# A first expert product with the weights standing in the array and 384 tokens running through

**Trace summary.** One profiled execution on the slowest core, in us unless ns is written; L12 is line 12 of the kernel. 1 busy time (PEld: TensorE's weight loads), 2 busy tenths in 40 slices (PEclk: granted clock), 3 DMA queues, 4 the chain that ended last, 5 costly groups with the idle time before them and its releaser, 6 DMA issues.

```text
span 583.9 us, 8699 instructions
## 1 busy us (share of the span) xinstructions
PE 490.5 (84%) x2647; PEld 347.8 (60%) x2647; DVE 485.3 (83%) x929; ACT 304.9 (52%) x601; POOL 186.9 (32%) x208
## 2 busy tenths in 40 slices
PE   7679878788787886967586698599999999999995
PEld 6444434343343433433132266599999999999994
DVE  2549999999999999999999863869888787877872
ACT  1657587485874758758762374233334334433431
POOL 0324454345444444454574831012111111111100
PEclk9897999989999899998556577889999999999996
DMA  8145290843908346094563100000000000000000
GB/s 303 67 111 154 72 255 11 190 129 84 243 13 204 110 110 155 16 225 128 124 142 102 48 1 0 2 7 8 7 7 14 7 7 13 7 7 7 13 7 13
DMA packets 17450, 45.58 MB, mean 78 GB/s; under 512 B 2801, under 2 KB 6993, under 8 KB 17431
## 3 DMA queue, kind: packets, MB, share of 16 engines
q1 hardware_dynamic: 16503, 45.03, 29.0%
q10 hardware_dynamic: 928, 0.33, 0.2%
HBM read 41.76 MB, written 3.59 MB: 78 GB/s over the span
## 4 chain that ended last, share of the span: by engine, by line
PE 43%; issue 28%; DVE 19%; POOL 6%; ACT 2%; DVEq 1%; POOLq 0%; ACTq 0%
PE psum L558 24%; PE psum L586 6%; DVE v L987 6%; DVE ch L1019 5%; DVE h L1007 3%; POOL vsum L823 3%; PE psum L569 3%; PE psum L334 2%; POOL u L861 1%; POOL xsum L852 1%; PE psum L371 1%; ACT hn L618 1%; PE psum L448 1%; PE psum L497 1%; PE psum L438 1%
## 5 line engine op out<-in xcount | busy, mean ns | idle before, releaser
L823 POOL TENSOR_TENSOR vsum<-v 128x888 f32<-128x888 f32 x63 | 108.0, 1714 | 138.7 <-DVE h L1007 129.6
L1007 DVE TENSOR_TENSOR_SCAN h<-abar,vsum 128x888 f32<-128x888 f32 x64 | 141.9, 2217 | 6.2
L618 ACT ACTIVATE abar<-abar,decay_bias 128x288 f32<-128x288 f32 x186 | 86.0, 526 | 58.4 <-DMA abar<-lnd_rows 58.3
L371 PE MATMUL psum<-u,spread 32*128 32x288 f32 x384 | 53.9, 496 | 42.3 <-DVE v L987 37.2
L618 ACT ACTIVATE h<-psum 128x576 f32<-128x576 f32 x54 | 35.0, 648 | 68.7 <-PE psum L558 68.7
L987 DVE TENSOR_TENSOR v<-psum,b_rows 128x864 f32<-128x864 f32 x64 | 66.2, 1034 | 3.3 <-PE psum L371 3.3
L1019 DVE TENSOR_TENSOR ch<-h,psum 128x864 f32<-128x864 f32 x64 | 66.7, 1042 | 1.2 <-PE psum L388 0.8
L371 PEld LDWEIGHTS psum<-u,spread 32*128 32x128 f32 x384 | 21.6, 200 | 75.9 <-DVE v L987 71.6
L334 PE MATMUL psum<-patch_sb,w_tok_sb 128*128 128x296 f32 x192 | 60.7, 442 | 0.0
L618 ACT ACTIVATE sg<-xg 128x288 f32<-128x288 f32 x54 | 24.0, 444 | 62.5 <-DVE xg L1211 62.5
L412 PE MATMUL psum<-ch,gather 128*32 128x288 f32 x384 | 48.6, 458 | 8.5 <-DVE ch L1019 8.5
(11 more groups left out here) (204 smaller groups left out, 843.0 us busy)
## 6 DMA issues: line engine op xcount, KB each, us to landing
abar<-lnd_rows SPq DMA_DIRECT2D x62, 444.0 KB, 8.6
patch_sb<-in_patches_dram SPq DMA_DIRECT2D x7, 888.0 KB, 12.3
lnd_rows<-lnd SPq DMA_DIRECT2D x48, 37.0 KB
out_dram<-ot SPq DMA_DIRECT2D x18, 96.0 KB, 1.6
raw_low<-in_w_low_dram SPq DMA_DIRECT2D x2, 576.0 KB
raw_tail<-in_w_tail_dram SPq DMA_DIRECT2D x2, 576.0 KB
patch_sb<-in_patches_dram SPq DMA_DIRECT2D x2, 444.0 KB, 4.9
w_tok_sb<-in_w_tok_dram SPq DMA_DIRECT2D x2, 384.0 KB, 4.0
```

What stands on the lines that cost most here:

```text
L371: mm = nc.tensor.matmul(images(bank(i, 128, W))[:, :, 1:], spread[rows, q, :], images(u[rows, par, k * W:(k + 1) * W])[:, :, 1:], start=Tr ...
L618: i = nc.scalar.activation(out, in_, f, **kw)
L823: nc.gpsimd.tensor_tensor(vsum[:, m % 2], v[:, m % 2, 0:3 * W], v[:, m % 2, 1:3 * W + 1], ALU.add).then_inc(s_vs, 1)
L1007: V.tensor_tensor_scan(f3(h[:, :, :]), f3(abar[:, m % AB]), vsum[:, m % 2], 0.0, ALU.mult, ALU.add).then_inc(s_h, 1)
```

**Old kernel.**

| what | value |
|---|---|
| median of three runs | 587.25 us |
| profiled execution, time / span | 585.66 / 583.9 us |
| PE busy, share of the span | 490.5 us, 84% |
| DVE busy | 485.3 us, 83% |
| ACT / POOL busy | 304.9 / 186.9 us |
| PE busy in 385 to 540 us (155 us) | 155 us, granted clock 1.00 |
| PE busy in 362 to 385 us (23 us) | 16.17 us, granted clock 0.84 |
| DVE busy in 385 to 540 us | 127.3 us |
| first expert product starts | 359.53 us |
| small routing steps of DVE for the first six tiles | 368.90 to 374.16 us |
| last second product starts / last normalisation starts | 574.88 / 581.19 us |

**Task.**

```python
def expert_ffn(x, W1, B1, W3, B3, W2, B2):
    h1 = jnp.einsum('td,edh->teh', x, W1) + B1        # h = 2 * 96
    h3 = jnp.einsum('td,edh->teh', x, W3) + B3
    g = swiglu(h1 * h3)    # xg = min(even, 7), xl = clip(odd, -7, 7); xg * sigmoid(1.702 * xg) * (xl + 1)
    return jnp.einsum('tei,eid->ted', g, W2) + B2
w, idx = gate(xt, gate_w, gate_b)                      # two of eight experts for each token
combine = jnp.einsum('tk,tke->te', w, jax.nn.one_hot(idx, E, dtype=w.dtype))
routed = jnp.einsum('ted,te->td', expert_ffn(xt, ...), combine)
out = routed + shared_ffn(xt, Ws1, Bs1, Ws3, Bs3, Ws2, Bs2)
h = _layernorm(h + out)
```

**Change tried.** The weights stand in the array, the tokens run through: a block is three tiles (384 tokens), and a chunk is 128 hidden channels, or 96 in the last. The nine experts of 96 channels become seven chunks: experts 0 to 6 have partitions 0 to 95 of a chunk each, and experts 7 and 8 are cut into 32 channels on partitions 96 to 127 of chunks 0 to 2 and 3 to 5. A unit is the product for the even or odd channels of a chunk (W1 in one bank, W3 in the next): eight products of 128 rows, and two of 64 rows for the rest of the tail's weights, in rows 0 to 63 and 64 to 127 of the array. Units use six banks in three slots. Biases are added by ScalarE and VectorE from `bias_sb`. Transposes of g, their copies and the staging of tokens by GpSimd are gone. The shares are transposed to rows (`combine_turned`), stored to DRAM and spread over partitions by DMA; GpSimd multiplies g by them. Second weights are loaded in pieces to their new partitions.

```diff
+BLOCK, SUBW = 3, 32
+BLOCKS, BW = TILES // BLOCK, BLOCK * 128
+KROWS = [128] * (CH - 1) + [HID]
+OROWS = [128] * (CH - 1) + [HID + NE]
+TURNS = {(0, 4): ((0, 6),), (1, 4): ((6, 14), (14, 18))}
...
-                for i, (a, w) in enumerate(((sh_hi, w_hi), (sh_hi, w_lo), (sh_lo, w_hi), (sh_tail, wt_hi),
-                                            (sh_rest, wt_lo))):
-                    for e in range(GRP):
-                        mm = nc.tensor.matmul(psum[:, b0 + e, 0:4 * HID], a[:, par, :], w[:, q * GRP + e, :],
-                                              start=(i == 0), stop=(i == 4))
+            def hidden(b, c, own):
+                slot, owner = SLOTS[b, c, own]
+                free_slot(owner)
+                cols, n = slice(b * BW, (b + 1) * BW), KROWS[c]
+                for role, bank_of in ((own, 2 * slot), (2 + own, 2 * slot + 1)):
+                    for i, (w, x) in enumerate(((w_hi, h_hi), (w_lo, h_hi), (w_hi, h_lo), (wt_hi, h_tail))):
+                        nc.tensor.matmul(psum[0:n, bank_of, 0:BW], w[:, c, role, 0:n], x[:, cols],
+                                         start=(i == 0), stop=False)
+                for first, bank_of in ((0, 2 * slot), (D1, 2 * slot + 1)):
+                    rows = slice(first, first + D1)
+                    mm = nc.tensor.matmul(psum[0:n, bank_of, 0:BW], wt_lo[rows, c, own, 0:n], tail_hi[rows, cols],
+                                          start=False, stop=True, tile_position=(first, 0))
                 mm.then_inc(s_hid, 1)
...
+            for b in range(BLOCKS):
+                for c in range(CH):
+                    for own in range(2):
+                        hidden(b, c, own)
+                    for first, last in TURNS.get((b, c), ()):
+                        combine_turned(first, last)
...
+                    if b and c % 2:
+                        residual((b - 1) * BLOCK + c // 2)
+                        experts_out((b - 1) * BLOCK + c // 2, 0, CH)
+            tail = range(TILES - BLOCK, TILES)
+            for t in tail:
+                residual(t)
+                experts_out(t, 0, CH - 1)
+            for t in tail:
+                experts_out(t, CH - 1, CH)
...
+            def own_h3(b, c, own):
+                k, n = (b * CH + c) * 2 + own, KROWS[c]
+                act.wait_ge(s_hid, k + 1)
+                fn(h3[0:n, k % 3, :], psum[0:n, 2 * SLOTS[b, c, own][0] + 1, 0:BW], ACT.Identity, s_h3,
+                   bias=bias_sb[0:n, c, 2 + own:3 + own])
...
+            def shared_out(b, c):
+                k, n, par = b * CH + c, KROWS[c], b % 2
+                pool.wait_ge(s_g1, k + 1)
+                if c == 0:
+                    pool.wait_ge(s_share[par], 48 * (b // 2 + 1))
+                part = share[par][0:n, c, :] if c < CH - 1 else share_end[:, par, :]
+                nc.gpsimd.tensor_tensor(g[0:n, par, c, :], g[0:n, par, c, :], part, ALU.mult).then_inc(s_g, 1)
...
+            def product(b, c, own):
+                k, n = (b * CH + c) * 2 + own, KROWS[c]
                 dve.wait_ge(s_h3, k + 1)
+                V.scalar_tensor_tensor(out=prod[0:n, own, :], in0=psum[0:n, 2 * SLOTS[b, c, own][0], 0:BW],
+                                       scalar=bias_sb[0:n, c, own:own + 1], in1=h3[0:n, k % 3, :],
+                                       op0=ALU.add, op1=ALU.mult).then_inc(s_prod, 1)
...
+            def chunk(b, c):
+                product(b, c, 0)
+                even_clipped(b, c)
+                if c:
+                    unshared(b, c - 1)
+                elif b:
+                    unshared(b - 1, CH - 1)
+                if b and c in (3, 5):
+                    out_scaled((b - 1) * BLOCK + (c - 3) // 2)
+                if b >= 2 and c == 0:
+                    out_scaled((b - 2) * BLOCK + 2)
+                product(b, c, 1)
+                odd_clipped(b, c)
+                if b and c in (2, 4, 6):
+                    out_stats((b - 1) * BLOCK + (c - 2) // 2)
...
+            for b in range(BLOCKS):
+                for c in range(CH):
+                    chunk(b, c)
+                    if (b, c) == (0, 0):
+                        probabilities()
+                    if (b, c) == (0, 1):
+                        group_ranks(ahead)
+                        masked(ahead)
+                    if (b, c) == (0, 2):
+                        pick(ahead, 0)
+                    if (b, c) == (0, 3):
+                        pick(ahead, 1)
+                        combined(ahead)
...
+            for t in range(TILES - BLOCK, TILES):
+                out_stats(t)
+                out_scaled(t)
```

More of the change, by code:

```diff
@@ L48, with unit_slots @@
 BY_PE = 2
-PIECES = 2 * GRP
+PARTS = 3
+PIECES = PARTS * GRP
+def unit_slots():
+    table, owner, n, units, turns = {}, [None] * 3, 0, 0, 0
+    for b in range(BLOCKS):
+        for c in range(CH):
+            for own in range(2):
+                table[b, c, own] = (n % 3, owner[n % 3])
+                owner[n % 3] = ("unit", units)
+                n, units = n + 1, units + 1
+            for first, last in TURNS.get((b, c), ()):
+                table[first] = (n % 3, owner[n % 3], turns)
+                owner[n % 3] = ("turn", turns)
+                n, turns = n + 1, turns + 1
+    return table
+SLOTS = unit_slots()
 V_ALOW, V_AHIGH, V_BDT, V_RMS, V_D, V_TB, V_BIAS, V_TAIL, V_N = 0, 16, 24, 26, 28, 30, 32, 33, 34
@@ L184, in vit_tower @@
         logits = sb("logits", [EXPERTS, TOKENS])
[L185 to L198, removed]
+        comb = sb("comb", T8)
+        comb_rows = sb("comb_rows", [NE, TOKENS])
+        h3 = sb("h3", [128, 3, BW])
+        prod = sb("prod", [128, 2, BW])
+        xg = sb("xg", [128, 2, BW])
+        xl = sb("xl", [128, BW])
+        sg = sb("sg", [128, 2, BW])
+        xa = sb("xa", [128, 2, BW])
+        g = sb("g", [128, 2, CH, BW])
+        share_end = sb("share_end", [HID, 2, BW])
+        share = [t.rearrange("p (c n) -> p c n", n=BW) for t in (res_low, res_high)]
         o6 = sb("o6", [128, 6])
@@ L236, in vit_tower, with w2_parts @@
         s_gl, s_gs, s_gx, s_comb = sem("gate_logits"), sem("gate_step"), sem("gate_exp"), sem("combine_ready")
[L237 to L240, removed]
+        s_hid, s_h3, s_prod = sem("hidden_ready"), sem("h3_copied"), sem("prod_ready")
+        s_clip, s_sig, s_xl, s_xa = sem("clipped"), sem("sigmoid_ready"), sem("xl_ready"), sem("xa_ready")
+        s_g1, s_g, s_op = sem("unshared_g_ready"), sem("g_ready"), sem("out_product")
+        s_turn, s_rowc, s_rowd = sem("combine_turned"), sem("combine_rows_copied"), sem("combine_rows_out")
+        s_share = [sem("shares_in0"), sem("shares_in1")]
+        s_grow = [sem("g_rows_in0"), sem("g_rows_in1")]
+        s_ostat, s_orstd, s_ot = sem("out_stat"), sem("out_rstd"), sem("out_tile")
+        s_out = [sem("out_stored0"), sem("out_stored1")]
         block = ctx.enter_context(nc.Block())
         N_CONSTS, N_W1, N_W2 = 3, 4, 3
+        def w2_parts():
+            parts = []
+            for e in range(CH):
+                at, end = e * HID, (e + 1) * HID
+                while at < end:
+                    n = min(end, (at // 128 + 1) * 128) - at
+                    parts.append((at - e * HID, e, at, n))
+                    at += n
+            for e in range(CH, NE):
+                for k in range(GRP):
+                    parts.append((HID, (e - CH) * GRP + k, e * HID + k * SUBW, SUBW))
+            return parts + [(HID, CH - 1, NE * HID, NE)]
+        W2_PARTS = w2_parts()
         @block.sync
@@ L306, in _ @@
             raw_weights(2)
-            sp.wait_ge(s_res, CREDIT + OCTS * 2)
[L308 to L313, removed]
+            for e in range(NE):
+                row = w13_rest[e // GRP, D1:D1 + 1, e % GRP, :]
+                if e < CH:
+                    sp.dma_start(bias_sb[0:HID, e, :], row.rearrange("o (r i) -> i (o r)", i=HID),
+                                 allow_slow_non_contiguous=True).then_inc(s_bias_in, 16)
+                else:
+                    for k in range(GRP):
+                        sp.dma_start(bias_sb[HID:128, (e - CH) * GRP + k, :],
+                                     row.rearrange("o (r s i) -> s i (o r)", s=GRP, i=SUBW)[k],
+                                     allow_slow_non_contiguous=True).then_inc(s_bias_in, 16)
@@ new lines, in _, with rows_to_dram, shares @@
+            sp.wait_ge(s_res, CREDIT + OCTS * 2)
+            for dst, c, first, n in W2_PARTS:
+                p = first % 128
+                sp.dma_start(w2_sb[dst:dst + n, c, :], w2[p:p + n, first // 128, :]).then_inc(s_w2b, 16)
+            def rows_to_dram(first, last):
+                own = slice(first * 128, last * 128)
+                sp.dma_start(comb_dram[:, own], comb_rows[:, own]).then_inc(s_rowd, 16)
+            def shares(b):
+                par, own = b % 2, slice(b * BW, (b + 1) * BW)
+                if b >= 2:
+                    sp.wait_ge(s_g, (b - 1) * CH)
```

(204 more changed lines are left out.)

204 lines of the change are left out of this document (83 added, 121 removed).

**Estimate beforehand.** TensorE was taken to bound the kernel from 359.5 us: block 0 to 390, five more blocks of 30 us to 540, 16 for the end, 556 in the span, 559 in time, plus 3 for waits: 562 us, range 553 to 575.

**After the run.** The kernel now needs 1.1% more time.

The changed kernel takes 593.89 us (median of four runs, 592.99 to 594.63) against 587.12 us before in the same comparison: a ratio of 1.0106, 95% interval 1.0066 to 1.0146. It is slower, by about 7 us. The profiled execution took 593.94 us, its span is 592.1 us.

The account below looks back on a forecast made before the run.

Parts of the forecast that it names:

- what had been added for waits and around the span: At block ends 3 us added for waits; around the span, 556 us in the span became 559 in time.
- 1.6 us for a unit: Expert stage on TensorE: eight whole products and two overlapping 64-row halves take 1.6 us, 22.4 us for 14 units.
- the scan's 32-row products: Trace before: 384 products of 32 rows, 496 ns each, in 53.9 us busy, taken to show that separate row groups overlap.
- A block of three tiles: Expert stage: 14 units and the second products with residual take 30 us per block instead of 33.9.
- second product with residual: Expert stage on TensorE: these stay as they were, about 7.4 us per block.
- VectorE's pace: Expert stage: VectorE at 24 us a block stays behind TensorE, except block 0, about 30 us with 8 to 9 of routing.
- The turns of g: Expert stage on TensorE: the seven transposes of g per tile go.
- the 6.83 us wait: First tiles of the expert stage: the wait of 6.83 us before is mostly replaced by work.
- the 16 predicted: Kernel's end: the last three tiles' second products, normalisations one after another and the store add 16 us.
- halves that don't overlap: Slower case in the expert units: the two 64-row halves don't overlap, 12 us; slower had 0.06 overall.
- the lower clock in the first blocks: Slower case: TensorE, held by VectorE in the first blocks, runs there at half clock, 40 us; slower had 0.06 overall.

**Why the prediction was wrong.**

The prediction was 562 us, faster; the kernel takes 593.89 us, 1.1% slower than the 587.12 us before (interval 0.7 to 1.5%).

The main cause is the price of changing TensorE's form. In each of the 84 units the array goes from products of 128 rows to a pair of 64-row products in its two halves and back, and each such visit costs about 0.38 us beyond the pair's own step. Three runs give that number: a unit, eight whole products and the pair, takes 1.96 us, without the pair 1.39 us, and a second pair right behind the first adds only 0.19 us, so 0.57 - 0.19 = 0.38 us is the visit; with the pairs of two units issued together a chunk (two units) took 3.53 us instead of 3.92, 0.39 us for the visit that was saved. 84 visits are 32 us. That the measured time lies 31.9 us above the predicted one is in part chance: the mis-sized units are 30 us of it, and a start 4.0 us later and an end 1.3 us longer are about made up for by what had been added for waits and around the span. With ten whole products per unit, and no halves, the kernel took 574.55 us, 0.982 of the time before: without the visits the change gains.

The trace shows what happens in a visit. Between whole products the load of the next weights lies under the product before it. At a change of form the load stands 0.18 to 0.25 us behind "issue", until what is in the array has nearly run out (at one unit's end the pair's load starts at 485.20 us, and the record of the product ahead ends at 485.27). The Trainium skill, in TensorEngine Tiling (Array Packing), section Key Properties, says: "Changing tiling mode (not just tile) drains the TensorE". The trace agrees, and the runs here give the price that the sentence leaves open, 0.38 us there and back with 384 columns at the full clock. That it is this drain, and not another cost of the change, no run here tells apart. Fewer rows by themselves don't cost it: in the kernel before the products of 66 rows, among those of 128, kept the step of 0.53 us for three.

```profile
473.05 0.69 PE L558 MATMUL psum<-wt_hi,sh_tail 128*128 128x384 f32 x3
473.58 0.69 PE L558 MATMUL psum<-wt_lo,sh_rest 66*128 66x384 f32 x3
474.11 0.22 PE L575 MATMUL psum<-id_r,sh_hi 128*128 128x128 f32 x1
```

Step by step:

- The prediction took 1.6 us for a unit, eight whole steps of 0.176 us and 0.2 us for the pair. That was the step that failed: a unit took 1.96 us, because the change of form had been put at nothing. The 0.2 us were drawn from the scan's 32-row products, 384 of them of 496 ns in 53.9 us of busy time, which do overlap. The overlap was right: a pair costs 0.19 us, and the prediction had 0.2. But those rows show six products of one form in a row, and their mean says nothing of the change between forms. The trace of before had a sign of it: in the normalising stage the weight loads of the 64-row turns of `res_high` stand 0.22 to 0.33 us behind "issue", each between whole ones (a line of it stands below).
- A block of three tiles, put at 30 us, was 35.2 in the steady part: 14 units of 1.96 us are 27.4 us, not 22.4, and second product with residual 7.8, not 7.4.
- From the first expert product to the last unit's end the prediction had 180.5 us, and it was 211.4. The 84 units' 0.36 us are 30 of these 30.9 us. The rest cancels, and that is luck: the prediction held block 0 to VectorE's pace, 30 us for 14 units that it put at 22.4 us, while in fact block 0 took 32.7 us for units of 27.4 us, because TensorE waited 1.9 us for the routing, turned the shares in 0.6 us, and two units at the lower clock took 2.8 us more. VectorE's pace did not set block 0, because slower units gave it time: TensorE waited for its product in one place only, 1.2 us. In the kernel without halves, with units of 1.39 us, TensorE waited 10.3 us for VectorE in the first two blocks, so VectorE is the next limit there.
- The turns of g did go, the 6.83 us wait did go, TensorE waited for neither GpSimd nor the DMA of the shares, and the end after the last unit was 17.3 us for the 16 predicted. What all this was worth shows in the 574.55 us with whole products.
- The expert stage was taken to start where it did, at 359.5 us, and started at 363.5. From the start of the last scan step to there are 34.2 us before and 34.1 us after, at the same granted clock (0.81 from 340 to 362 us), so all of the 4.0 us arise by the end of the scan. 2.0 us of them were there by 288 us (a scan step at 286.02 before, 288.01 after); in four variants of the changed kernel with the same scan this step began between 285.75 and 287.21, so much of that belongs to the one execution. The other 2.0 us come back: the last scan step begins 41.4 us after this one, in three of the variants too, not 39.3 us as before. In the last two groups of the scan GpSimd's subtractions for the rests of the expert weights are 18 instructions of 22.9 us, not 12 of 16.8. The nine scan steps in that stretch sum to 23.7 us instead of 21.6, which is all of the 2.0 us. With one subtraction per expert for the tail, in the kernel with whole products, the stretch was 40.2 us and the nine steps 22.2. That the rests lengthen the scan's steps is read from the traces and was not tried by itself.
- The way to a slower kernel that the prediction named was another one: halves that don't overlap (12 us; ten steps of 0.176 us instead of 1.6 us would be 13), and the lower clock in the first blocks (40 us); its 611 us leaves out the 3 us for waits that its 562 us has. The halves did overlap. The lower clock did come, but for two units and 2.8 us.

A line of the trace before, of the weight loads in the normalising stage:

```profile
335.21 0.18 PEld L427 LDWEIGHTS psum<-id_sb,res_high 64*128 64x128 f32 x1 [0.22 <-issue]
```

The following lines of the changed kernel's timeline show GpSimd and VectorE near the end of the scan.

```profile
319.03 1.67 POOL L924 TENSOR_TENSOR vsum<-v 128x888 f32<-128x888 f32 x1 [2.38 <-DVE h L1106]
...
320.66 0.99 POOL L929 TENSOR_TENSOR w_lo<-raw_low,w_hi 128x384 fp32r<-128x384 f32 x1
...
320.93 2.59 DVE L1106 TENSOR_TENSOR_SCAN h<-abar,vsum 128x888 f32<-128x888 f32 x1
321.73 2.83 POOL L934 TENSOR_TENSOR wt_lo<-raw_tail,wt_hi 64x192 fp32r<-64x192 f32 x2
...
324.64 1.67 POOL L924 TENSOR_TENSOR vsum<-v 128x888 f32<-128x888 f32 x1
324.74 3.43 DVE L1106 TENSOR_TENSOR_SCAN h<-abar,vsum 128x888 f32<-128x888 f32 x1
326.27 2.69 POOL L929 TENSOR_TENSOR w_lo<-raw_low,w_hi 128x384 fp32r<-128x384 f32 x1
328.21 1.05 DVE L1118 TENSOR_TENSOR ch<-h,psum 128x864 f32<-128x864 f32 x1
...
329.39 2.10 DVE L1106 TENSOR_TENSOR_SCAN h<-abar,vsum 128x888 f32<-128x888 f32 x1
```

The sum `vsum` at 319.03 starts 2.38 us after GpSimd was free, and the one at 324.64 starts right behind the rests, with no idle time before it. VectorE doesn't stand idle for it: the scan step that takes this sum, at 329.39, starts when VectorE is done with the instruction ahead of it. What is longer is the scan step beside the sum, 3.43 us where the median is 2.01.

**What to carry to other kernels.**

Count the changes of TensorE's form, not only its products: two half products that run side by side save a step of 0.17 us each time, and lose 0.38 us if whole products stand before and behind them. Where rests don't fill the rows, fill them (here the same weights twice, against the tail's first part and rest) and keep the form, or gather many half products into one visit (two pairs in one visit saved 0.39 us of TensorE's time, but the kernel only 4.3 us in all, in one run, in part because VectorE got its inputs later). An overlap seen in a row of like products is evidence for that row, not for one pair among others.

**What the runs showed of the hardware that was not expected.**

- A change from 128-row to 64-row products and back costs 0.38 us at full clock, about two steps of a 384-column product; the cost lies in the step into the form (0.27 us instead of 0.17), in the first pair (0.37 instead of 0.19) and in the first step after it (0.28 instead of 0.17).
- GpSimd's subtraction of 128 x 384 takes 0.99 us where it starts ahead of a scan step of VectorE (320.66), and that scan step then takes 2.59 us instead of 2.01 (320.93); where it starts while a scan step is under way (326.27) it takes 2.69 us. The Trainium skill, in SBUF — State Buffer, section SBUF: two separate sides, says that a VectorE instruction with two SBUF inputs and a GpSimd instruction that reads SBUF lock a shared pair of ports against each other, and that the one that starts first has it for the whole instruction. The 1.7 us that GpSimd loses in the second order, and the 0.6 us that VectorE loses in the first, agree with that; that it is this lock was not tried here.
